# Splitting weights and x in smaller pieces at other places, and closing the last normalization in two halves

## What was changed

The weights are split pair by pair: pairs 0, 1 and 2 where the three pieces stood, pairs 3 to 7 one in each step, on ScalarE behind the last exponentials of a step and on VectorE behind the first minima of the next. The second sequence's x is split in two halves, in steps 3 and 4 on ScalarE and 4 and 5 on VectorE, at the same places. The last group's statistics, power, application and store are each done in two halves of two blocks; the first half's statistics stand between the products of the last expert step.

```diff
-        X_PARTS = [slice(0, HALF), slice(HALF, T), slice(T, B * T)]
-        W_PARTS = [slice(0, 2 * P), slice(2 * P, 4 * P), slice(4 * P, PAIRS * 2 * P)]
+        X_PARTS = [slice(n * HALF, (n + 1) * HALF) for n in range(B * T // HALF)]
+        W_PARTS = [slice(n * 2 * P, (n + 1) * 2 * P) for n in range(PAIRS)]
...
-                    if s in (0, 1):
+                    if s < PAIRS - 1:
                         pe.wait_ge(w_low_ready, s + 3)
...
@@ scalar
                 exponentials(s, 7)
-                if s == 2:
-                    split_x(2)
...
                 for i in BLOCKS_AT[1:]:
                     exponentials(s, i)
+                if s + 3 < PAIRS:
+                    split_w(s + 3)
+                if s in (3, 4):
+                    split_x(s - 1)
...
@@ vector
                 minimum(s, (7,), 7)
+                if 3 <= s + 2 < PAIRS:
+                    split_w(s + 2)
+                if s in (4, 5):
+                    split_x(s - 2)
                 minimum(s, (6,), 6)
                 invert_sums(s, 7)
-                if s == 2:
-                    split_x(2)
...
@@ sync
+        for h in range(2):
+            sp.wait_ge(final_ready, GROUPS + h)
+            sp.dma_start(out[:, half_rows(h), :], final[:, half_rows(h), :]).then_inc(stored[LAST + h], 16)
...
@@ gpsimd
-        norm_root(nc, pool, norm4, 3, minus_half)
+        for h in range(2):
+            j = half_blocks(h)
+            pool.wait_ge(norm4["variance_ready"], LAST * GB + (h + 1) * GB // 2)
+            nc.gpsimd.tensor_scalar(shifted[:, j], moments[:, j, 1], EPS, None, ALU.add).then_inc(norm4["shifted_ready"], 1)
+            pool.wait_ge(norm4["shifted_ready"], LAST + 1 + h)
+            nc.gpsimd.tensor_tensor(inverse[:, j], shifted[:, j], minus_half[:, j], ALU.pow).then_inc(norm4["inverse_ready"], 1)
...
@@ vector, combine(step)
             for j in range(GB):
                 n = g * GB + j
+                if step == GROUPS * E1 - 1 and j == GB // 2:
+                    m.then_inc(expert_read, 1)
+                    statistics4_half(0)
...
+        def statistics4_half(h):
+            stats, moments = norm4["stats"][LAST % 2], norm4["moments"][LAST % 2]
+            dve.wait_ge(expert_read, GROUPS * E1 + h)
+            dve.wait_ge(final_ready, LAST - 1)
+            for j in range(GB)[half_blocks(h)]:
+                nc.vector.bn_stats(stats[:, j, :], y[:, LAST * GB + j, :]).then_inc(norm4["stats_ready"], 1)
+            dve.wait_ge(norm4["stats_ready"], LAST * GB + (h + 1) * GB // 2)
+            for j in range(GB)[half_blocks(h)]:
+                nc.vector.bn_aggr(moments[:, j, :], stats[:, j, :]).then_inc(norm4["variance_ready"], 1)
+
+        def apply4_half(h):
+            moments, inverse = norm4["moments"][LAST % 2], norm4["inverse"][LAST % 2]
+            dve.wait_ge(norm4["inverse_ready"], LAST + 1 + h)
+            for j in range(GB)[half_blocks(h)]:
+                n = LAST * GB + j
+                m = nc.vector.tensor_scalar(final[:, n, :], y[:, n, :], moments[:, j, 0:1], inverse[:, j:j + 1],
+                                            ALU.subtract, ALU.mult)
+            m.then_inc(final_ready, 1)
...
-        statistics4(GROUPS - 1)
-        apply4(GROUPS - 1)
+        statistics4_half(1)
+        apply4_half(0)
+        apply4_half(1)
```

More of the change, by code:

```diff
@@ L115, in softmax_attention @@
         masks = sb("masks", [P, T], BF16)
-        X_PARTS = [slice(0, HALF), slice(HALF, T), slice(T, B * T)]
-        W_PARTS = [slice(0, 2 * P), slice(2 * P, 4 * P), slice(4 * P, PAIRS * 2 * P)]
-        x_loaded = [sem(f"x_loaded{n}") for n in range(len(X_PARTS))]
+        X_PARTS = [slice(n * HALF, (n + 1) * HALF) for n in range(B * T // HALF)]
+        W_PARTS = [slice(n * 2 * P, (n + 1) * 2 * P) for n in range(PAIRS)]
+        x_loaded = [sem(f"x_loaded{n}") for n in range(3)]
         w_loaded = sem("w_loaded")
@@ L169, in _ @@
             sp.dma_start(w_parts[:, 1:, :], pairs[:, 1:, :]).then_inc(w_rest_loaded, 16)
-            sp.dma_start(x_raw[:, X_PARTS[2]], x_t[P:2 * P, :]).then_inc(x_loaded[2], 16)
+            sp.dma_start(x_raw[:, T:], x_t[P:2 * P, :]).then_inc(x_loaded[2], 16)
             sp.dma_start(wo[:, :, :], w_o).then_inc(w_o_loaded, 16)
@@ L310, in split_x @@
             def split_x(n):
-                act.wait_ge(x_loaded[n], 16)
+                act.wait_ge(x_loaded[min(n, 2)], 16)
                 nc.scalar.activation(x_hi[:, X_PARTS[n]], x_raw[:, X_PARTS[n]], ACT.Copy).then_inc(x_high_ready, 1)
@@ L1395, in rows, with half_rows, half_blocks @@
         return slice(g * GB, (g + 1) * GB)
+    LAST = GROUPS - 1
+    def half_rows(h):
+        return slice(LAST * GB + h * GB // 2, LAST * GB + (h + 1) * GB // 2)
+    def half_blocks(h):
+        return slice(h * GB // 2, (h + 1) * GB // 2)
     def two(name, shape, dt=F32):
@@ L1461, in mixture_of_experts @@
     final_ready = sem("final_ready")
-    stored = [sem(f"stored{g}") for g in range(GROUPS)]
+    stored = [sem(f"stored{n}") for n in range(GROUPS + 1)]
     norm4 = norm_buffers(sb, sem, "norm4")
     def sync_program(sp):
-        for g in range(GROUPS):
+        for g in range(LAST):
             sp.wait_ge(final_ready, g + 1)
             sp.dma_start(out[:, rows(g), :], final[:, rows(g), :]).then_inc(stored[g], 16)
-        for g in range(GROUPS):
-            sp.wait_ge(stored[g], 16)
+        for h in range(2):
+            sp.wait_ge(final_ready, GROUPS + h)
+            sp.dma_start(out[:, half_rows(h), :], final[:, half_rows(h), :]).then_inc(stored[LAST + h], 16)
+        for n in range(GROUPS + 1):
+            sp.wait_ge(stored[n], 16)
     def gpsimd_program(pool):
@@ L1487, in gpsimd_norms @@
         norm_root(nc, pool, norm4, 2, minus_half)
-        norm_root(nc, pool, norm4, 3, minus_half)
+        shifted, moments, inverse = (norm4[name][LAST % 2] for name in ("shifted", "moments", "inverse"))
+        for h in range(2):
[4 more added lines that the diff above has]
+            nc.gpsimd.tensor_tensor(inverse[:, j], shifted[:, j], minus_half[:, j], ALU.pow).then_inc(norm4["inverse_ready"], 1)
     def turn_x3(pe, g):
```

## What the kernel has to compute

```python
k = einsum('ahe,bce->bach', W_K, x)          # x: 2 x 1024 x 128, W: 16 heads x 64 x 128
q = einsum('ahe,bce->bach', W_Q, x)
v = einsum('ahe,bce->bach', W_V, x)
masked = tril(einsum('bach,baCh->bacC', k, q)) - 1e10 * (1.0 - mask)
attn = softmax(masked / sqrt(64), axis=-1)
z = einsum('bach,bacC->baCh', v, attn)
x = layernorm(x + W_O z)
x = layernorm(x + ffn(x))
x = layernorm(x + sigmoid_attention(x))
x = layernorm(x + mixture_of_experts(x))      # 8 experts, the closing normalization
```

## The kernel as it stood

| | before |
|---|---|
| median of the runs | 611.43 us |
| profiled execution's own time | 611.81 us |
| span of the profile | 610.0 us |
| TensorE busy | 566.6 us (93%) |
| ScalarE busy | 443.2 us (73%) |
| VectorE busy | 429.1 us (70%) |
| GpSimd busy | 156.7 us (26%) |
| TensorE busy in the 16 us from 43 to 59 us | 15.94 us |
| TensorE busy in the 17 us from 59 to 76 us | 16.38 us |

### Profiler output for the unedited kernel

How to read it: one execution, slowest core, us unless ns; L and a number is a source line. 1 busy time by engine, 2 the same in 40 slices (tenths; PEclk the granted TensorE clock), 3 DMA queues, 4 the chain that set the end, 5 groups by cost and what they waited for, 6 DMA issues and landing times. The chain is left out here.

```text
span 610.0 us, 12089 instructions
## 1 busy us (share of the span) xinstructions
PE 566.6 (93%) x4395; PEld 338.5 (55%) x4395; DVE 429.1 (70%) x1219; ACT 443.2 (73%) x794; POOL 156.7 (26%) x344
## 2 busy tenths in 40 slices
PE   6899999999999999999998899798898999999992
PEld 5565566556655665565554498533433333377882
DVE  4676866766676667766774438857777777778886
ACT  5877878787878788887885514588899999944440
POOL 0021111111121112011111212164484543432025
PEclk9999999999999999999997999999999999999997
DMA  6000000000000000000000030200000000000001
GB/s 211 1 1 2 0 2 2 2 2 1 0 2 2 1 2 1 2 1 1 1 2 2 1 134 2 72 1 1 2 2 1 2 1 2 2 2 2 1 2 69
DMA packets 4730, 8.14 MB, mean 13 GB/s; under 512 B 928, under 2 KB 3008, under 8 KB 4672
## 3 DMA queue, kind: packets, MB, share of 16 engines
q1 hardware_dynamic: 4672, 7.38, 3.6%
HBM read 6.33 MB, written 1.05 MB: 12 GB/s over the span
## 5 line engine op out<-in xcount | busy, mean ns | idle before, releaser
L302 ACT ACTIVATE a_e<-a_e,a_min 128x1024 f32<-128x1024 f32 (+7 forms) x256 | 195.3, 765 | 37.1 <-DVE a_min L365 36.3
L365 DVE CUSTOM_DVE_ANT_0 a_e<-psum,a_masks 128x1024 f32<-128x1024 f32 (+7 forms) x256 | 179.9, 754 | 42.9 <-PE psum L214 42.9
L229 PE MATMUL psum<-a_e,a_vs 128*64 128x512 f32 (+3 forms) x768 | 143.7, 501 | 6.3 <-POOL a_vs L436 5.5
L1029 ACT ACTIVATE z_t<-psum 128x1024 f32<-128x1024 f32 x144 | 134.4, 1047 | 9.9 <-PE psum L858 9.7
L436 POOL TENSOR_TENSOR a_vs<-a_v,a_rec 128x128 f32<-128x128 f32 x128 | 52.6, 411 | 294.2 <-DVE a_rec L373 204.5
L229 PEld LDWEIGHTS psum<-a_e,a_vs 128*64 128x64 f32 x768 | 47.6, 137 | 82.6 <-issue 43.8
L953 PE MATMUL psum<-z_t,m_v 128*32 128x512 f32 (+3 forms) x832 | 77.7, 474 | 5.6 <-DVE z_t L1202 4.1
L214 PE MATMUL psum<-a_qh,a_kh 64*128 64x384 f32 (+3 forms) x384 | 74.1, 381 | 1.8 <-DVE a_min L365 1.3
L214 PE MATMUL psum<-a_qh,a_kl 64*128 64x384 f32 (+3 forms) x384 | 66.5, 340 | 0.0
L214 PE MATMUL psum<-a_ql,a_kh 64*128 64x384 f32 (+3 forms) x384 | 66.5, 341 | 0.0
L214 PEld LDWEIGHTS psum<-a_qh,a_kh 64*128 64x128 f32 x384 | 36.5, 185 | 39.0 <-DVE a_min L365 20.3
(11 more groups left out here) (172 smaller groups left out, 802.7 us busy)
## 6 DMA issues: line engine op xcount, KB each, us to landing
m_work<-in_x_rows SPq DMA_DIRECT2D x2, 512.0 KB, 6.0
z_t<-in_w SPq DMA_DIRECT2D x2, 512.0 KB
out<-z_t SPq DMA_DIRECT2D x4, 256.0 KB, 2.0
z_t<-in_w_kq SPq DMA_DIRECT2D x1, 896.0 KB, 7.3
z_t<-in_x_t SPq DMA_DIRECT2D x2, 256.0 KB, 3.3
z_t<-in_w_v SPq DMA_DIRECT2D x1, 512.0 KB, 5.2
z_t<-in_x_t SPq DMA_DIRECT2D x1, 512.0 KB, 8.1
wo<-in_w_o SPq DMA_DIRECT2D x1, 512.0 KB, 8.7
```

The source lines that it names most:

```text
L229: m = pe.matmul(z_acc[h * DH0:(h + 1) * DH0, c0:c1], v_scaled[i][:, h, :], e[h][i][:, c0:c1], start=(PLACE[i] == 0), stop=True, skip_group ...
L302: nc.scalar.activation(e[h][i][:, :], e[h][i][:, :], ACT.Exp, bias=row_min[:, h, i:i + 1], scale=-1.0, accum_out=row_sum[:, h, i:i + 1]).t ...
L365: nc.vector.tensor_tensor_reduce(e[h][i][:, :], scored(s, what, i, h), masks[:, T - w:T], 1.0, LARGEST, ALU.add, ALU.min, row_min[:, h, i: ...
L1029: nc.scalar.activation(a[n % RING1][:, 2 * pair:2 * pair + 2, 0:width_of(t)], slot_of(s, t, pair), ACT.Sigmoid, scale=4.0 * DH1 ** -0.5).t ...
```

## A guess before measuring

The prediction took TensorE as nearly always busy through the first attention, with nothing overlapping at the end. 1.0 + 0.56 + 0.8 = 2.4 us off 611.43 gave about 609.1 us, 8 times in 10 between 608.0 and 610.6.

## On the chip

Run time stayed within half a per cent, up by 0.3%.

The changed kernel took 613.4 us (median of 8 runs, 611.58 to 613.99) against 611.12 us of the kernel before (median of 8 runs, 610.7 to 612.88): ratio 1.003, interval 1.0017 to 1.0043, so 2.3 us slower. The profiled execution after took 612.82 us, its span is 611.0 us.

The account below looks back on a forecast made before the run.

Parts of the forecast that it names:

- three gains: Step 0's weight split 1.0 us, step 2's x split 0.56 us, the end of the kernel 0.8 us: 2.4 us together.
- The large weight split in step 0: First attention, step 0: ScalarE's 1536-column split, 1.48 us, becomes a 256-column piece; 1.0 us of TensorE's idle time counted gone.
- Moving the x split out of step 2: First attention, step 2: without the second batch's x split, its 0.56 us over step 1 should go.
- The new pieces fit into idle time: First attention: VectorE's pieces stand in 2.02 us of idle time, ScalarE's at the step's end before work awaiting TensorE.
- The forecast's own way to a slower kernel: First attention: ScalarE's small pieces, about 3.3 us, all delay next exponentials, ending near 612.5 us; chance of slower 0.04.
- The closing in halves: Kernel's end: shorter last normalization, earlier statistics, half-size last store, though GpSimd's power may cost 1.04 us twice; 0.8 us gained.

## Afterwards

### Why the prediction was wrong

The forecast was 609.1 us, 2.4 us faster; the kernel became 2.3 us slower. The step that failed is the one that isn't in it: the first products of the kernel. The forecast added up three gains and counted nothing for the time up to the first scores, without a reason; it doesn't mention the changed condition in the projections, which holds for s = -1 too, the value by which the kernel fills the first q and k. What the runs showed in its place is a wait that costs 4.27 us there.

**The main cause** is a wait that the change added by accident. The condition went from "s is 0 or 1" to "s is below 7", which holds for s = -1, so the first q and k projections also waited for the low part of the value weights, which they don't read. The changed kernel's trace shows TensorE idle for 9.29 us until VectorE had made it. TensorE's first product moved from 5.66 to 9.29 us. With that wait alone put into the kernel before, it took 613.96 us against 610.59 (0.45% to 0.8% slower). With the wait alone taken out of the changed kernel, it took 607.79 us (0.3% to 0.56% faster than the kernel before).

**Why 3.6 us of late start cost 4.7 us in the profiled execution.** VectorE's first minimum, which needs the first scores, came 4.72 us later (19.18 against 14.46). In the kernel before, the first six steps from one 512-column product to the next took about 0.43 us, the later ones mostly 0.23; after the change all twelve products of the two projections followed each other by about 0.43. 512 columns in 0.43 us is TensorE's 1.2 GHz level, on an engine that had been idle since the start. Six more slow products at 0.2 us each make 1.2 us, by an estimate from these spacings, and 1.09 us are to be explained. The granted clock in the profile reads 1.00 over the first 24 us all the same, so here the spacing has to be read. The number of slow products also varies without the wait: it was 6 in the kernel before, 10 with the closing in halves alone, 10 in the changed kernel without the wait and all 12 with the splits alone. The Trainium skill, TensorE: Matmul & The Clock Gate, Part 1 on the clock gate, says that one kernel shows different counts of cold matmuls from run to run. The traces agree as far as they go: these counts are from four kernels with the same first products, and none was profiled twice. So one pair of executions doesn't give the price of the wait. Over six profiled executions, two with the wait and four without, the first minimum came 4.27 us later with it.

**The large weight split in step 0, forecast at 1.0 us: right.** With a 0.41 us piece in place of 1.48 us, the idle time before the weighing of block 6 fell from 1.40 to 0.34 us and step 0 from 21.66 to 20.54 us.

**Moving the x split out of step 2, forecast at 0.56 us: right, and partly given back.** Of the 16 steps of the first attention, counted from 0, step 2 fell from 21.27 to 20.62 us. Step 3 grew from 20.62 to 20.91 and step 4 from 20.88 to 20.98, alike in the three kernels with the splits (20.89 to 20.91, and 20.93 to 20.98). In step 3 of the changed kernel VectorE stood idle for 0.33 us before its minimum at 91.94 us, for which the profile names no releaser; what causes it stays open. Steps 0 to 14 together gained 1.38 us where 1.56 was forecast.

**The new pieces fit into idle time: right, but for what steps 3 and 4 gave back.** After the first minima of step 1 VectorE still waits 1.77 us for scores behind its 0.42 us piece. At the end of step 2 ScalarE still waits 1.27 us for TensorE behind its 0.40 us piece, and at the end of step 3, with a piece of x there too, 0.90 us. The forecast's own way to a slower kernel, all of the small pieces on ScalarE delaying the next step, did not happen; the slowdown came from elsewhere.

**The closing in halves, forecast at 0.8 us: right.** From VectorE's first operation on the last expert step's products to the end it took 6.81 to 6.84 us in three kernels with the halves and 7.51 to 7.55 in three without, 0.71 us less. The power on two columns took 0.72 us against 1.04 on four, so twice costs 0.39 us more than once (0.72 + 0.71), and the first runs beside VectorE's last products and the second half's statistics.

The sum of the three, 4.27 - 1.38 - 0.71 = 2.18 us slower, meets the measured 2.28 (1.0 to 2.6 by the interval). Without the wait, the sum is 2.09 us faster; measured were 1.8 to 3.4. The parts by themselves meet it less well: by its times the wait alone cost 3.4 us (2.7 to 4.9) and the splits alone gained 2.9 (2.1 to 3.7). So the sign and the cause are shown, and the price of the wait and of the splits only to about 1 us.

### What to carry to other kernels

When a list of cases in a condition becomes a bound, put in every value that the caller uses, the prologue's -1 and -2 above all: the reads that the wait guards are the test of whether it belongs there. In a trace after a change, look first at the earliest wait of the busiest engine, and ask whether it reads what it waited for. And cut the span at marks that the change can't move: an untouched stretch that differs by several us between executions says how little a single span proves.

### What the runs showed of the hardware

The stretch from the end of the first attention to the last expert step, which no line of the change touches, ran from 273.57 to 277.56 us in six profiled executions, in the order of their mean granted clock (0.991 to 0.983). In all six TensorE waited 2.9 us for GpSimd in the last attention step; in the 10 us from the end of that wait the granted clock read 0.73, 0.83, 0.83, 0.85, 0.86 and 1.00. GpSimd's power took 0.72 us on 128x2 elements and 1.04 on 128x4; the add before it took 0.23 us on either.
